# Expert routing by an eight-wide sort and match-replace, and two transposed-token buffers used in turn in a loop of two batches a pass

## The chip, the cores and the metric

The kernel runs on one core of one Trainium2 chip. The metric is device microseconds (us) of one execution; the lower the better. A core has five engines that run side by side and are tied by semaphores: TensorE (PE, with its weight loads as PEld), VectorE (DVE), ScalarE (ACT), GpSimd (POOL) and SyncE (SP, which here issues the DMAs). Each engine works through its own instructions in the order written. A matrix product is made of three passes of 32-bit matmuls (high by high, and the two crossed products of high and low parts), so each value lives as a pair `_hi`, `_lo`.

## The reference, cut to what matters

Six encoder layers run first and are not touched. Then, for each of 8 batches of 512 tokens, a banded attention and a mixture of 2 shared and 16 routed experts:

```
scores = sigmoid(x @ w_gate.T)                        # 16 experts, 4 groups of 4
group_scores = top_k(scores of a group, 2).sum()      # per group
allowed = the 2 groups of highest group_scores
masked = where(allowed, scores, -inf)
idx = top_k(masked, 4)                                # four experts of a token
w = scores[idx]; w = w / (w.sum() + 1e-6)
routed = sum over experts of w * (silu(x @ w1.T) * (x @ w3.T)) @ w2.T
out = h + routed + shared
```

## The kernel before, in words

`encoder` is followed by `experts`, which is written as a software pipeline over batches. While the experts of batch v are computed (`moe`), the attention of batch w = v + 1 (`attn`) and the start of the one after it (`more`) are laid between them. A batch has 18 slots, one for each expert (0 and 1 are the shared ones). `slots(w, v, ...)` holds the 18 slots and `end(...)` what follows them. `schedule` writes them out for each engine: once without experts (w = 0), then a hardware loop `Fori` over six values of v (w = 1 to 6), then two stretches written out straight (w = 7 with v = 6, and the last, v = 7, without attention). Every pass through the loop ends with a branch back on each engine; its values are counted with registers.

On PE, slot k is `up(v, k, 0)` and `up(v, k, 1)` (banks `ps_g`, `ps_u`: 6 matmuls of 512 columns each) and then `down(v, k - 1, 0)` and `down(v, k - 1, 1)` (bank `ps_y` or a half of `ps_s`), with pieces of attention between. `up(v, k, 0)` waits until `silu(v, k - 1)` on DVE has read `ps_g`; `down(v, 1, 0)` waits until `add_expert(v, 0, 1)` on DVE has added the last half of expert 0 into `acc`. Between them stand `tanh` and `act_high` on ACT and `act_low` on POOL.

The tokens of batch w, transposed, are made near the end of the slots of w (`yT_high` on ACT, `yT_low` on DVE) into `yT_next`, while the experts of the batch before still read `yT`. In `end`, `move(w)` copies `yT_next` to `yT`: `_hi` on ACT (L1189), `_lo` on DVE (L1339), and the first `up` of the next batch waits for `moved_hi` and `moved_lo`.

`gate(w, part)` on DVE makes the routing weights in five parts. Part 0 (sigmoid, group scores) stands in slot 16 of the batch itself. Parts 1 to 4 stand in the next batch's slots: part 1 (which groups are allowed, the masked scores `g_m`) ahead of `silu(v, 0)`, part 2 behind `times_u(v, 0)`, part 3 at the end of slot 0, part 4 at the end of slot 1, and then `add_expert(v, 0, 1)`. The weights are needed from expert 2 on. Parts 2 to 4 rank all 16 scores of a token by comparing each with each: tiles of 128x1024 elements (`g_a`, `g_b`), of which `before16` breaks ties. Every operation of `gate` waits for the one before it by the semaphore `gate_step`.

## Time and profile before

| | before |
|---|---|
| runs, median (lowest to highest) | 2906.37 us (2903.96 to 2911.9), 3 runs |
| the profiled execution, its own time | 2897.27 us |
| its span, first to last instruction | 2895.5 us |
| PE busy | 2706.2 us, 93% |
| DVE busy | 2238.1 us, 77% |
| POOL, ACT busy | 1532.3 us, 1429.5 us |
| mean granted PE clock | 0.973 |

Busy is time in which at least one instruction of the engine ran. The experts' part takes the last 1078 us of the span. A row of the trace tells when an instruction began, how long it took, and in brackets how long its engine had stood idle before it and what ended that idle time; "issue" there is idle time that no semaphore or transfer in the profile explains.

### The profile page before, as it was taken

How to read it: one execution, taken by the hardware profiler on the slowest of the kernel's cores; microseconds unless marked ns; L12 is line 12 of the kernel's file. 1: busy time of each engine (PE TensorE's matmuls, PEld its weight loads, DVE VectorE, ACT ScalarE, POOL GpSimd, SP SyncE). 2: the span in 40 equal slices, each digit the busy share in tenths (PEclk: the TensorE clock that was granted, in tenths of full speed). 3: DMA queues.
4: the chain of work that ended last, by engine and by line, in shares of the span. 5: the costliest groups of instructions: out<-in, count | busy, mean ns of one | idle time of the engine just before them, and what ended most of it. 6: DMA issues, size and time to landing. Idle time of an engine off the chain costs nothing. (4 is left out here: it accounts for less than half of the span.)

```text
span 2895.5 us, 60716 instructions
## 1 busy us (share of the span) xinstructions
PE 2706.2 (93%) x20768; PEld 2436.8 (84%) x20768; DVE 2238.1 (77%) x5394; ACT 1429.5 (49%) x3050; POOL 1532.3 (53%) x1290
## 2 busy tenths in 40 slices
PE   3999999999999999999999999569999999999989
PEld 3899989998999899989998998458887887888877
DVE  5777887788778877787778775368888888888876
ACT  2555545555555555555555553446364453636542
POOL 6555665556555655565556555545353352535432
PEclk8999999999999999999999999679999999999999
DMA  5100010001000100010000010432222212222222
GB/s 121 50 15 14 20 51 15 14 19 51 15 14 19 51 15 14 19 51 15 14 19 21 15 43 15 147 118 64 76 62 67 73 58 63 65 75 61 63 74 84
DMA packets 57391, 134.76 MB, mean 47 GB/s; under 512 B 7360, under 2 KB 22976, under 8 KB 57152
## 3 DMA queue, kind: packets, MB, share of 16 engines
q1 hardware_dynamic: 55616, 127.43, 13.5%
q0 software_dynamic: 1536, 4.20, 0.8%
q8 instruction: 143, 2.34, 0.3%
q14 instruction: 96, 0.79, 0.1%
HBM read 90.97 MB, written 15.47 MB: 37 GB/s over the span
## 5 line engine op out<-in xcount | busy, mean ns | idle before, releaser
L258 POOL TENSOR_TENSOR hid_lo<-hid,hid_hi 128x512 fp32r<-128x512 f32 x384 | 504.0, 1319 | 66.0 <-ACT hid_hi L349 62.1
L344 ACT ACTIVATE hid<-ps_hid,b 128x512 f32<-128x512 f32 x384 | 264.5, 689 | 442.5 <-PE ps_hid L36 408.0
L1094 POOL TENSOR_TENSOR e_act_lo<-e_act_f,e_act_hi 128x512 fp32r<-128x512 f32 x144 | 187.6, 1303 | 528.2 <-ACT e_act_hi L1149 524.8
L34 PE MATMUL ps_hid<-w_hi,hid_lo 128*128 128x256 f32 x1536 | 443.1, 288 | 3.0 <-POOL hid_lo L258 3.0
L36 PE MATMUL ps_hid<-w_hi,hid_hi 128*128 128x256 f32 x1536 | 435.5, 283 | 0.0
L35 PE MATMUL ps_hid<-w_lo,hid_hi 128*128 128x256 f32 x1536 | 435.3, 283 | 0.0
L280 POOL TENSOR_TENSOR rs<-ve,minus_half 128x1 f32<-128x1 f32 x192 | 131.5, 685 | 520.8 <-DVE ve L531 520.8
L34 PE MATMUL ps_hid<-h1T_hi,w_lo 128*128 128x512 f32 x768 | 309.6, 403 | 10.1 <-issue 7.7
L35 PE MATMUL ps_hid<-h1T_lo,w_hi 128*128 128x512 f32 x768 | 305.5, 398 | 0.0
L36 PE MATMUL ps_hid<-h1T_hi,w_hi 128*128 128x512 f32 x768 | 301.2, 392 | 0.0
L34 PEld LDWEIGHTS ps_hid<-w_hi,hid_lo 128*128 128x128 f32 x1536 | 295.9, 193 | 5.3 <-POOL hid_lo L258 3.5
L35 PEld LDWEIGHTS ps_hid<-w_lo,hid_hi 128*128 128x128 f32 x1536 | 295.4, 192 | 2.1
L36 PEld LDWEIGHTS ps_hid<-w_hi,hid_hi 128*128 128x128 f32 x1536 | 294.9, 192 | 0.0
L354 ACT ACTIVATE ps_s<-ps_s 128x512 f32<-128x512 f32 x192 | 113.3, 590 | 327.3 <-PE ps_s L667 327.3
L349 ACT ACTIVATE hid_hi<-hid 128x512 fp32r<-128x512 f32 x384 | 242.8, 632 | 15.1
L543 DVE SCALAR_TENSOR_TENSOR state<-x,rs,be 128x256 f32 (+1 forms) x192 | 160.5, 836 | 92.3 <-POOL rs L280 86.8
L34 PE MATMUL ps_m<-v_hi,exp_lo 128*128 128x258 f32 x768 | 220.1, 287 | 6.0 <-DVE exp_lo L476 6.0
L35 PE MATMUL ps_m<-v_lo,exp_hi 128*128 128x258 f32 x768 | 218.8, 285 | 0.0
L36 PE MATMUL ps_m<-v_hi,exp_hi 128*128 128x258 f32 x768 | 217.3, 283 | 0.0
L1166 ACT ACTIVATE e_s<-e_s,e_negmax 128x128 f32<-128x128 f32 x512 | 198.5, 389 | 29.5 <-DVE e_negmax L1297 26.7
L276 POOL TENSOR_TENSOR rs<-ve,minus_half 128x1 f32<-128x1 f32 x192 | 131.5, 685 | 144.1 <-DVE ve L492 142.2
L501 DVE SCALAR_TENSOR_TENSOR h<-x,rs,be 128x256 f32<-128x256 f32 x192 | 162.9, 849 | 53.2 <-POOL rs L276 49.8
(218 smaller groups left out, 7997.9 us busy)
## 6 DMA issues: line engine op xcount, KB each, us to landing
e_w_lo<-lower SPq DMA_DIRECT2D x144, 384.0 KB, 3.0
hraw<-state SPq DMA_DIRECT2D x48, 512.0 KB, 2.9
w_raw<-in_w SPq DMA_DIRECT2D x12, 1024.0 KB, 10.5
e_w_raw<-in_moe SPq DMA_DIRECT2D x18, 384.0 KB, 3.6
lower<-e_w_lo SPq DMA_DIRECT2D x18, 384.0 KB, 2.6
hidden<-state SPq DMA_DIRECT2D x8, 512.0 KB, 3.0
e_x<-hidden SPq DMA_DIRECT2D x8, 512.0 KB, 4.6
out<-e_acc SPq DMA_DIRECT2D x8, 512.0 KB, 5.0
```

The source lines that it names most:

```text
L34: pe.matmul(out, a[1], b[0], start=first, stop=False)
L35: pe.matmul(out, a[0], b[1], start=False, stop=False)
L36: return pe.matmul(out, a[0], b[0], start=False, stop=last)
L258: pool.tensor_tensor(hid_lo[:, f, :], hid[f % 2][:, :], hid_hi[:, f, :].bitcast(F32), ALU.subtract).then_inc(hid_lo_ready, 1)
L276: pool.tensor_tensor(rs1[:, i:i + 1], ve1[:, i:i + 1], minus_half[:, :], ALU.pow).then_inc(rs1_ready, 1)
L280: pool.tensor_tensor(rs2[:, i:i + 1], ve2[:, i:i + 1], minus_half[:, :], ALU.pow).then_inc(rs2_ready, 1)
L344: act.activation(hid[f % 2][:, :], ps_hid[f % 2][:, :], ACT.Relu, bias=b1[:, f:f + 1]).then_inc(hid_ready, 1)
L349: act.activation(hid_hi[:, f, :], hid[f % 2][:, :], ACT.Copy).then_inc(hid_hi_ready, 1)
L501: dve.scalar_tensor_tensor(out=h1[par][:, i, :], in0=x1[:, i % 2, :], scalar=rs1[:, i:i + 1], in1=be1[:, :], op0=ALU.mult, op1=ALU.add).th ...
L543: dve.scalar_tensor_tensor(out=state[:, bass.ds(at, 1), i, :].rearrange("p b d -> p (b d)"), in0=x2[:, i % 2, :], scalar=rs2[:, i:i + 1], ...
L1094: pool.tensor_tensor(lo[:, :], act_f[:, :], hi[:, :].bitcast(F32), ALU.subtract).then_inc(act_lo, 1)
L1166: m = act_e.activation(s[n % 2][:, h, :], s[n % 2][:, h, :], ACT.Exp, bias=negmax[:, n % 2, h:h + 1], accum_out=rowsum[:, n % 2, h:h + 1])
```

## The change

Three things change.

The transposed tokens get two buffer pairs, `yT[0]` and `yT[1]`, used in turn. `yT_high` and `yT_low` write buffer `par`, `up` reads buffer `1 - par`; `move`, its copies on ACT and DVE and its two semaphores are gone, and the first `up` waits for `yT_lo`.

A buffer must be known when the code is written, so the hardware loop now has three passes of two batches each, written one behind the other.

Parts 2 to 4 of `gate` rank differently. Part 2 takes the eight highest of a token's 16 masked scores (`max`, one for each of the four token tiles) and overwrites the lower four with -1. Part 3 replaces in the scores each of the four that are left by -2 (`match_replace`, four again). Part 4 makes weights of the scores that became -2. Two small memsets (`g_mark`) stand ahead of the first `max` and of the first `match_replace`. `before16` is no longer loaded, so the constants are seven loads, not eight.

```diff
-GATE_OPS = 25
-GATE_PARTS = 6, 15, 17, 19, GATE_OPS
+GATE_OPS = 30
+GATE_PARTS = 6, 15, 20, 24, GATE_OPS
...
-        yT = pair("yT", [P, KD, T])
-        yT_next = pair("yT_next", [P, KD, T])
+        yT = [pair(f"yT{i}_", [P, KD, T]) for i in range(2)]
...
-            with eng.Fori(0, BATCH - 2) as v:
-                slots(v + 1, v, True, True, True)
-                end(v + 1, v, True, True, True)
+            with eng.Fori(0, BATCH // 2 - 1) as p:
+                for i in range(2):
+                    slots(2 * p + i + 1, 2 * p + i, 1 - i, True, True, True)
+                    end(2 * p + i + 1, 2 * p + i, 1 - i, True, True, True)
...
-            def move(w):
-                wait(act_e, u_ps, 18 * w)
-                act_e.activation(yT[0][:, :, :], yT_next[0][:, :, :].bitcast(F32), ACT.Copy).then_inc(moved_hi, 1)
...
-            def move(w):
-                wait(dve, u_ps, 18 * w)
-                dve.tensor_copy(yT[1][:, :, :], yT_next[1][:, :, :].bitcast(F32)).then_inc(moved_lo, 1)
...
+                elif part == 2:
+                    dve.memset(g_mark[:, 0:1], 0.0)
+                    for i in range(TT):
+                        then(dve.max(g_best[:, i, :], g_m[:, i, :]), last=i < TT - 1)
+                    then(dve.memset(g_best[:, :, TOP:8], -1.0))
+                elif part == 3:
+                    dve.memset(g_mark[:, 1:2], 0.0)
+                    for i in range(TT):
+                        then(dve.match_replace(out=g_left[:, i, :], in_to_replace=g_best[:, i, :],
+                                               in_values=g_m[:, i, :], imm_value=-2.0), last=i < TT - 1)
                 else:
-                    ranks(g_rank[:, :, :], g_m[:, :, :], before16[:, :, :], EXPERTS, (part - 2,))
-                if part == 4:
-                    then(dve.scalar_tensor_tensor(out=g_w[:, :, :], in0=g_rank[:, :, :], scalar=float(TOP),
-                                                  in1=g_s[:, :, :],
+                    then(dve.tensor_tensor(g_w[:, :, :].rearrange("p i (g e) -> p (i g) e", e=4), four,
+                                           g_ok[:, :].unsqueeze(2).broadcast_to([P, TT * GROUPS, 4]), ALU.mult))
+                    then(dve.scalar_tensor_tensor(out=g_w[:, :, :], in0=g_left[:, :, :], scalar=-1.5,
+                                                  in1=g_w[:, :, :],
                                                   op0=ALU.is_lt, op1=ALU.mult))
...
-                        pe.wait_ge(moved_hi, v + 1)
-                        pe.wait_ge(moved_lo, v + 1)
+                        pe.wait_ge(yT_lo, 2 * v + 2)
...
-                pe.wait_ge(consts_in, 16 * 8)
+                pe.wait_ge(consts_in, 16 * 7)
```

PE before, where the body of the loop ends (the last half of `down` of expert 17) and what follows it in the program is the straight stretch of w = 7:

```order
L34 MATMUL e_ps_s<-e_w_hi,e_act_lo 128x256
L35 MATMUL e_ps_s<-e_w_lo,e_act_hi 128x256
L36 MATMUL e_ps_s<-e_w_hi,e_act_hi 128x256
L961 REGISTER_ALU
L961 COMPARE_AND_BRANCH
L34 MATMUL e_ps_g<-e_yT_hi,e_w_lo 128x512
L35 MATMUL e_ps_g<-e_yT_lo,e_w_hi 128x512
L36 MATMUL e_ps_g<-e_yT_hi,e_w_hi 128x512
```

PE of the change, at the end of the first of the two batches of a pass (ISA is an instruction that sets or waits by a register):

```order
L34 MATMUL e_ps_s<-e_w_hi,e_act_lo 128x256
L35 MATMUL e_ps_s<-e_w_lo,e_act_hi 128x256
L36 MATMUL e_ps_s<-e_w_hi,e_act_hi 128x256
L1512 ISA
L944 REGISTER_ALU
L34 MATMUL e_ps_g<-e_yT__hi,e_w_lo 128x512
L35 MATMUL e_ps_g<-e_yT__lo,e_w_hi 128x512
L36 MATMUL e_ps_g<-e_yT__hi,e_w_hi 128x512
```

There is no branch between these two batches; the pass of two batches ends as the body did before, with a REGISTER_ALU and a COMPARE_AND_BRANCH.

DVE before, parts 2 to 4 of `gate` in the straight stretch of w = 7, from `times_u(v, 0)` (L1353) to `add_expert(v, 0, 1)` (L1368):

```order
L1353 SCALAR_TENSOR_TENSOR e_act_f<-e_th,e_ps_u 128x512
L1391 TENSOR_TENSOR e_g_a<-e_g_m 128x1024
L1392 TENSOR_TENSOR e_g_b<-e_g_m 128x1024
L1394 TENSOR_TENSOR e_g_b<-e_g_b,e_before 128x1024
L1395 TENSOR_TENSOR e_g_a<-e_g_a,e_g_b 128x1024
L1345 SCALAR_TENSOR_TENSOR e_th<-e_th,e_ps_g 128x512
L1353 SCALAR_TENSOR_TENSOR e_act_f<-e_th,e_ps_u 128x512
L1368 SCALAR_TENSOR_TENSOR e_acc<-e_ps_y,e_weight,e_h 128x256 x2
L1281 TENSOR_TENSOR e_vw<-e_ps_p,e_bv 128x16x16 x4
L1397 TENSOR_REDUCE e_g_rank<-e_g_a 128x64
L1424 SCALAR_TENSOR_TENSOR e_g_w<-e_g_rank,e_g_s 128x64
```

DVE of the change, the same stretch in the second batch of a pass of the loop (MAX and MATCH_REPLACE work on one token tile each; L1343 is `times_u`, L1335 `silu`):

```order
L1343 SCALAR_TENSOR_TENSOR e_act_f<-e_th,e_ps_u 128x512
L1410 MEMSET e_g_mark 128x1
L1412 MAX e_g_best<-e_g_m 128x8 x4
L1373 REGISTER_ALU
L1413 MEMSET e_g_best 128x4x4
L1373 REGISTER_ALU
L1416 MEMSET e_g_mark 128x1
L1418 MATCH_REPLACE e_g_left<-e_g_best,e_g_m 128x16 x4
L1373 REGISTER_ALU
L1334 REGISTER_ALU
L1335 SCALAR_TENSOR_TENSOR e_th<-e_th,e_ps_g 128x512
```

Four operations of 128x1024 ahead of `silu(v, 1)` have become eleven small ones; the fifth large one, the reduction of part 4, has become a product of 128x64.

## Rows read from the trace of the kernel before

**Rows 1.** Part 1 of the page: engine, busy us (share) xinstructions.
```profile
PE 2706.2 (93%) x20768; PEld 2436.8 (84%) x20768; DVE 2238.1 (77%) x5394; ACT 1429.5 (49%) x3050; POOL 1532.3 (53%) x1290
```

**Rows 2.** Busy time by stretch, two looped batches: length, busy (xcount) by engine, PEclk, DMA.
```profile
2308.80:2436.48 127.68, 120.77 (x1144) 104.24 (x1145) 104.97 (x223) 61.98 (x190) 53.11 (x43) 0.97 0.21 66
2436.48:2561.76 125.28, 118.45 (x1144) 101.61 (x1145) 104.25 (x223) 61.97 (x190) 53.12 (x43) 1.00 0.22 67
```

**Rows 3.** Waits of 1960 to 2880 us: us in total, times, longest.
```profile
PE e_ps_g L34 <- issue: 13.1, 5, 3.0
```

**Rows 4.** PE in order of time at the first branch back: start, duration, [idle before].
```profile
2055.80 0.38 PE L34 MATMUL e_ps_y<-e_w_hi,e_act_lo 128*128 128x256 f32 x1 [1.20 <-POOL e_act_lo L1094]
...
2060.00 0.49 PE L34 MATMUL e_ps_g<-e_yT_hi,e_w_lo 128*128 128x512 f32 x1 [2.52 <-issue]
...
2078.95 0.39 PE L34 MATMUL e_ps_y<-e_w_hi,e_act_lo 128*128 128x256 f32 x1 [0.49 <-DVE e_acc L1368]
```

**Rows 5.** PE at the second and the fourth branch back.
```profile
2183.12 0.38 PE L34 MATMUL e_ps_y<-e_w_hi,e_act_lo 128*128 128x256 f32 x1 [1.18 <-POOL e_act_lo L1094]
...
2206.48 0.39 PE L34 MATMUL e_ps_y<-e_w_hi,e_act_lo 128*128 128x256 f32 x1 [0.49 <-DVE e_acc L1368]
...
2436.48 0.38 PE L34 MATMUL e_ps_y<-e_w_hi,e_act_lo 128*128 128x256 f32 x1 [1.18 <-POOL e_act_lo L1094]
...
2459.47 0.39 PE L34 MATMUL e_ps_y<-e_w_hi,e_act_lo 128*128 128x256 f32 x1 [0.49 <-DVE e_acc L1368]
```

**Rows 6.** PE where the loop has ended and straight code follows.
```profile
2687.26 0.38 PE L34 MATMUL e_ps_y<-e_w_hi,e_act_lo 128*128 128x256 f32 x1 [1.18 <-POOL e_act_lo L1094]
...
2688.78 0.40 PE L34 MATMUL e_ps_g<-e_yT_hi,e_w_lo 128*128 128x512 f32 x1
...
2706.57 0.36 PE L34 MATMUL e_ps_y<-e_w_hi,e_act_lo 128*128 128x256 f32 x1 [0.58 <-DVE e_acc L1368]
```

**Rows 7.** DVE at the first branch back: the copy of move, and what follows it.
```profile
2055.07 1.16 DVE L1339 CAST e_yT_lo<-e_yT_next_lo 128x1024 fp32r<-128x1024 f32 x1
2056.89 0.88 DVE L1368 SCALAR_TENSOR_TENSOR e_acc<-e_ps_y,e_weight,e_acc 128x256 f32<-128x256 f32 x2 [0.67 <-PE e_ps_y L36]
```

**Rows 8.** ACT there: its next operation behind its own copy.
```profile
2062.14 0.60 ACT L1144 ACTIVATE e_th<-e_ps_g 128x512 f32<-128x512 f32 x1 [6.88 <-PE e_ps_g L36]
```

**Rows 9.** DVE in the last batch: parts 2 to 4 of gate, from first to last.
```profile
2812.91 1.22 DVE L1391 TENSOR_TENSOR e_g_a<-e_g_m 128x1024 f32<-128x1024 f32 x1
...
2818.91 0.69 DVE L1345 SCALAR_TENSOR_TENSOR e_th<-e_th,e_ps_g 128x512 f32<-128x512 f32 x1
...
2821.07 1.21 DVE L1397 TENSOR_REDUCE e_g_rank<-e_g_a 128x64 f32<-128x1024 f32 x1
...
2823.39 0.87 DVE L1368 SCALAR_TENSOR_TENSOR e_acc<-e_ps_s,e_weight,e_h 128x256 f32<-128x256 f32 x2
```

**Rows 10.** PE in the last batch, slots 2 and 3.
```profile
2819.74 0.47 PE L34 MATMUL e_ps_g<-e_yT_hi,e_w_lo 128*128 128x512 f32 x1 [2.73 <-DVE e_th L1345]
...
2824.31 0.39 PE L34 MATMUL e_ps_s<-e_w_hi,e_act_lo 128*128 128x256 f32 x1 [0.87 <-DVE e_acc L1368]
```

**Rows 11.** DVE, small operations of gate: the dearest, and two others.
```profile
2800.06 0.55 DVE L1403 RECIPROCAL e_g_s<-e_g_e 128x64 f32<-128x64 f32 x1
...
2810.65 0.22 DVE L1417 TENSOR_TENSOR e_g_m<-e_g_s,e_g_ok 128x64 f32<-128x64 f32 x1
2810.91 0.22 DVE L1419 TENSOR_TENSOR e_g_m<-e_g_m,e_g_okm 128x64 f32<-128x64 f32 x1
```

**Rows 12.** A looped batch: DVE's silu of expert 1.
```profile
2071.81 0.69 DVE L1345 SCALAR_TENSOR_TENSOR e_th<-e_th,e_ps_g 128x512 f32<-128x512 f32 x1
```

**Rows 13.** The same batch: PE's up of expert 2.
```profile
2075.56 0.40 PE L34 MATMUL e_ps_g<-e_yT_hi,e_w_lo 128*128 128x512 f32 x1
```

**Rows 14.** The experts' start: SP's loads of before4 and before16.
```profile
1828.58 0.91 SPq L994 DMA_DIRECT2D e_before<-in_before  x2
```

**Rows 15.** The experts' start: PE's first product, and what it waited for.
```profile
1837.14 0.80 PE L34 MATMUL e_ps_s<-e_xT_hi,e_wq_lo 128*128 128x512 f32 x1 [10.42 <-DMA e_bo<-in_bo]
```

More of the change, by code:

```diff
@@ L850, in experts @@
         hmask, hmask2 = sb("hmask", [P, HC]), sb("hmask2", [P, HALF_C])
-        before4, before16 = sb("before4", [P, 4, 4]), sb("before16", [P, 16, 16])
+        before4 = sb("before4", [P, 4, 4])
         bq, bk = sb("bq", [P, KD]), sb("bk", [P, KD])
@@ L1122, in begin @@
                 pool.wait_ge(hmask2_ready, 1)
-            schedule(pool, begin, slots, lambda w, v, attn, moe, more: None)
+            schedule(pool, begin, slots, lambda w, v, par, attn, moe, more: None)
         @block.scalar
@@ L1194, in gate_exp_of, with slots @@
                 act_e.activation(g_e[:, :, :], ps_gate, ACT.Exp, scale=-1.0).then_inc(gate_exp, 1)
-            def slots(w, v, attn, moe, more):
+            def slots(w, v, par, attn, moe, more):
                 for k in range(SLOTS):
@@ L1222, in slots @@
                             xT_high(w + 1, 1)
-            def end(w, v, attn, moe, more):
-                if attn:
-                    move(w)
             def begin():
@@ L1231, in begin @@
                 xT_high(0, 1)
-            schedule(act_e, begin, slots, end)
+            schedule(act_e, begin, slots, lambda w, v, par, attn, moe, more: None)
         @block.vector
@@ L1383, in then, with ranks @@
                         dve.wait_ge(gate_step, GATE_OPS * w + done[0])
-                def ranks(out_, scores_, before, size, which=(0, 1, 2)):
-                    g = g_a[:, :, 0:size, 0:size]
-                    e = g_b[:, :, 0:size, 0:size]
+                def ranks(out_, scores_, before, size):
+                    g, e = g_a[:, :, :, :], g_b[:, :, :, :]
                     other = scores_.unsqueeze(2).broadcast_to([P, TT, size, size])
                     own = scores_.unsqueeze(3).broadcast_to([P, TT, size, size])
-                    if 0 in which:
-                        then(dve.tensor_tensor(g, other, own, ALU.is_gt))
-                        then(dve.tensor_tensor(e, other, own, ALU.is_ge))
-                    if 1 in which:
-                        then(dve.tensor_tensor(e, e, before.unsqueeze(1).broadcast_to([P, TT, size, size]), ALU.mult))
-                        then(dve.tensor_tensor(g, g, e, ALU.max))
-                    if 2 in which:
-                        then(dve.tensor_reduce(out_, g, AX_X, ALU.add))
+                    then(dve.tensor_tensor(g, other, own, ALU.is_gt))
+                    then(dve.tensor_tensor(e, other, own, ALU.is_ge))
+                    then(dve.tensor_tensor(e, e, before.unsqueeze(1).broadcast_to([P, TT, size, size]), ALU.mult))
+                    then(dve.tensor_tensor(g, g, e, ALU.max))
+                    then(dve.tensor_reduce(out_, g, AX_X, ALU.add))
                 four = g_s[:, :, :].rearrange("p i (g e) -> p (i g) e", e=4)
@@ L1433, in gate, with slots @@
                 assert done[0] == GATE_PARTS[part], done[0]
-            def slots(w, v, attn, moe, more):
+            def slots(w, v, par, attn, moe, more):
                 for k in range(SLOTS):
@@ L1485, in slots, with end @@
                         gate(v, k + 3)
-            def end(w, v, attn, moe, more):
+            def end(w, v, par, attn, moe, more):
                 if moe:
                     add_expert(v, SLOTS - 2, 1, attn)
-                if attn:
-                    move(w)
-                if moe:
                     add_expert(v, SLOTS - 1, 0, attn)
-                if moe:
                     add_expert(v, SLOTS - 1, 1, attn)
@@ L1509, in _, with up @@
         def _(pe):
-            def up(v, e, which):
+            def up(v, par, e, which):
                 hi, lo = w_hi[:, e, :], w_lo[e % 3]
@@ L1651, in turn_y, with logits @@
                 turn(y, j, ps_yT).then_inc(yT_ps, 1)
-            def logits(w):
+            def logits(w, par):
                 pe.wait_ge(yT_lo, 2 * w + 2)
@@ L1697, in slots, with end @@
                         down(v, k - 1, 1, attn)
-            def end(w, v, attn, moe, more):
+            def end(w, v, par, attn, moe, more):
                 if more:
```

47 lines of the change are left out of this document (24 added, 23 removed).

## The prediction

> **What bounds the kernel now.** The first view is part 1 of the page: PE is busy for 93% of the span, the next engine for 77% [rows 1]. So an edit counts only where PE stands idle or runs slowly, and time taken from DVE counts only where PE waits for DVE. The second view is the busy time by stretch, cut at the first `down` of expert 17 of each batch: a looped batch takes 125.3 to 127.7 us, of which PE is busy 118 to 121 [rows 2]. The reader is to see how little is left: some 5 to 7 us of idle time a batch. The third view is the waits, which say where it is. The largest of PE's in the looped part has no partner: 13.1 us of "issue" in five waits ahead of the first matmul into `ps_g` [rows 3]. There are five branches back among six passes, so I looked at each in order of time. The routing's own waits show in the same view in order of time, and are taken up below.
>
> **The branches.** At the first branch back PE ends its last matmul of the batch near 2057.5 and starts the next batch at 2060.00, after 2.52 us of "issue" [rows 4]. That gap is not all of the cost. Take two fixed points in the program, the first `down` of expert 17 and the first `down` of expert 1 of the next batch, with the same matmuls between them. At this branch they are 2078.95 - 2055.80 = 23.15 us apart [rows 4]; at the second 23.36 and at the fourth 22.99 [rows 5]. Where the loop has ended and the same code stands straight, they are 2706.57 - 2687.26 = 19.31 apart, and `up` of expert 0 starts at 2688.78, right behind the last `down`, with no idle time printed [rows 6]. So a branch costs 3.7 to 4.05 us, 3.84 at the first: the gap, and slower matmuls behind it.
>
> The change has three passes of two batches, so two of the five branches stay and three go. The ones that go are the first, the third and the fifth. The term is 3 x 3.84 = **11.5 us**, with 3 x 3.68 = 11.0 and 3 x 4.05 = 12.2 as its ends. The cost is read from the same kernel's straight code, so it does not rest on a theory of the gap; what it does rest on is that a branch, and not the place in the pipeline, makes it.
>
> **The buffers.** The removed copies are worth nothing of themselves. On DVE the copy takes 1.16 us (2055.07 to 2056.23), and behind it DVE stands idle for 0.67 until PE has made `ps_y` [rows 7]; what hides it is PE's own last `down`. Without that cover it would be 1.16 a batch. On ACT the next operation waits 6.88 us for PE [rows 8].  The new wait of the first `up`, for `yT_lo`, is met in slot 15 of the batch before, and nothing queues behind it.
>
> **The routing in the seven batches with attention.** Part 4 stands ahead of `add_expert(v, 0, 1)`, for which PE waits before `down` of expert 1: 0.49 us in the looped batches, 0.58 in the straight one [rows 4 to 6]. In the last batch part 4 runs from 2821.07 to 2823.39, 2.32 us, of which the large reduction is 1.21 [rows 9]. One product of 128x64 takes its place, 0.26 from start to start [rows 11]. So part 4 shrinks by about 1.0, more than the 0.49 to 0.58 that PE waits, and this does not depend on the price of the new operations, since between them and part 4 DVE must wait for PE's attention values in any case. The term is 6 x 0.49 + 0.58 = **3.5 us**; its ends are 0, if DVE is late for another reason, and 3.5.
>
> Parts 2 and 3 hide behind PE in these batches: `silu` of expert 1 ends at 2072.50 [rows 12] and PE asks for it at 2075.56 [rows 13], 3.06 us later. Making it earlier gains nothing.
>
> **The routing in the last batch.** Here no attention stands between, and it shows: PE waits 2.73 us for `silu` of expert 1 and 0.87 for `add_expert` [rows 10]. Parts 2 and 3 took 2812.91 to 2818.91, 6.0 us [rows 9]. PE was ready at 2819.74 - 2.73 = 2817.01. The new parts hold eleven operations, none of which the trace of before shows in this form. The nearest rows are the small ones of `gate`, a token tile of 16 values being smaller than any of them: 0.26 from start to start for 128x64, and at the dear end a reciprocal of 0.55 [rows 11]. I take 0.22 each, 2.4 us; `silu` then ends at 2812.91 + 2.4 + 0.69 = 2816.0, a microsecond ahead of PE. The dear end is 8 x 0.58 + 3 x 0.22 = 5.3 us, `silu` at 2818.9, a wait of 1.9, and a gain of 0.8 instead of 2.7. The second wait goes with part 4 (1.0 shorter) and with the earlier `silu`. The two waits are 3.6 together; I take **3.3**, with 0.8 and 3.6 as ends.
>
> A rule speaks against my price. The row that is nearest, 0.22 us for a small operation of 128x64 [rows 11], prices one instruction. The Trainium skill, Vector Engine (DVE) Microarchitecture Reference, section "The match/index hardware and the swap-based sort pattern", has a separate load of the eight values ahead of each match-replace, so each of the four would be two instructions. By that rule parts 2 and 3 would take four steps more, an estimate of 2.4 + 0.9 = 3.3 us, and `silu` would end at 2816.9, still just ahead of 2817.01; the sum would be the same by both.
>
> **The load of `before16`.** SP issues two loads in 0.91 us [rows 14], and PE's first product waits for the last constant issued behind them [rows 15]. One load less brings that forward by 0.46; I take **0.5**, with 0 as the other end, since weights are loaded there too.
>
> **The sum.** 11.5 + 3.5 + 3.3 + 0.5 = 18.8 us off the profiled execution's own 2897.27, that is 2878.5. The runs of before have a median of 2906.37, 9.1 above the profiled execution, and spread over 8 us; the same saving from the median gives **2887.6**, and that is the number forecast. With the low ends of all terms the saving is 11.0 + 0 + 0.8 + 0 = 11.8, with the high ends 12.2 + 3.5 + 3.6 + 0.5 = 19.8. A measurement of this kernel can tell about 0.3%, 8.7 us, from no change.
>
> **The rivals.**
>
> *The gap stays.* Its place would be the boundary of batches, not the branch: code or weights for the next batch come late there whatever stands between. For it: the profile names no releaser, and all five gaps lie at the same place. Against it: the boundary behind the loop, with the same work, has none [rows 6]. Then 11.5 are missing: 18.8 - 11.5 = 7.3, 2899.1, no change that can be told. 0.07.
>
> *The clock.* Of two looped batches with the same matmuls, one took 127.68 at a mean granted clock of 0.97, the other 125.28 at 1.00 [rows 2]: 2.4 us for a while at 1.2 instead of 2.4 GHz that the branch does not explain, since both begin with one. Batches start at other times after the change, and it may strike more of them. With four more of these, 18.8 - 9.6 = 9.2, 2897.2, at the edge of what can be told. Against it: less idle time on PE should not make it more frequent. 0.10, of which I give 0.06 to faster and 0.04 to the same.
>
> *The sort is dear, and the kernel slower.* One mechanism: `max` and `match_replace` on DVE take so long that `silu` of expert 1 is late for PE in every batch, and the experts behind it on DVE with it. The point from which it decides: parts 2 and 3 may take 6.0 + 3.06 = 9.1 us before a looped batch waits at all [rows 9, 12, 13]. At X us for both parts the loss is 7 (X - 9.1) + (X - 6.0) against sure gains of 15.5. They meet at X = 10.6, about 1.3 us for each of the eight. At 1.5 us each, X = 12.7: 25.2 + 6.7 - 15.5 = 16.4 us slower, 2922.8. For it: two operations that no row shows, with a chain of semaphores between them. Against it: a whole 128x1024 takes 1.22 [rows 9], and 16 values are a sixty-fourth of that. 0.03.
>
> *As forecast*, with the saving between its low and high ends: 0.80.
>
> **How the numbers follow.** The likeliest case gives 2887.6, and alone it would lie in 2883 to 2895, the ends of its terms and 2 to 3 us for the median's own spread. Faster by over 0.3%: 0.80 + 0.06 = 0.86. Within 0.3%: 0.07 + 0.04 = 0.11. Slower: 0.03. The range takes in the first two rivals and a shift of the median by a few us, as its own spread allows: 2879 to 2899.
>
> **What would show it.** Of five gaps of "issue" ahead of `up` of expert 0 two are left, before w = 3 and w = 5; the three others read like the boundary behind the loop, 19.3 us between the two points and less the 0.58. PE's wait of 0.49 before `down` of expert 1 is gone in all seven. In the last batch the waits of 2.73 and 0.87 are gone or under 1 together. DVE is busy for less by some 5 us a batch, and by the copy. No PE wait is left for `yT`. Wrong would be: a gap in the middle of a pass; gaps at the two branches left that are longer than 3.0; new operations above 0.6 us; more stretches at the lower clock.

## The result: 25 us off the median, more than forecast

| | before | change |
|---|---|---|
| runs beside each other, median (lowest to highest) | 2905.91 us (2903.63 to 2916.18) | 2880.57 us (2877.01 to 2882.98), 6 runs |
| ratio, 95% interval | | 0.9905 [0.9888, 0.9922] |
| the profiled execution, its own time | 2897.27 us | 2881.84 us |
| its span | 2895.5 us | 2880.0 us |
| mean granted PE clock | 0.973 | 0.972 |

The forecast was 2887.6, in a range of 2879 to 2899. The direction was right. The saving, 25.3 us by the medians and 27.6 by the ratio, is larger than the 18.8 forecast, and by the ratio it lies just outside the range (2906.37 x 0.9905 = 2878.8). The two profiled executions differ by only 15.4. So three numbers ask for a reason: 18.8, 25 and 15.4. The account by slots below gives 21.1 where all work is at the full clock.

Part 1 of the page after, beside [rows 1]: DVE has lost 50 us of work, PE has the same.

```profile
PE 2707.2 (94%) x20768; PEld 2442.6 (85%) x20768; DVE 2188.0 (76%) x5474; ACT 1424.0 (49%) x3042; POOL 1531.9 (53%) x1290
```

PE's waits in the experts' part: first before, then after (us in total, times, longest). The line "issue" is that of [rows 3].

```profile
PE e_ps_g L34 <- issue: 13.1, 5, 3.0
PE e_ps_y L34 <- POOL e_act_lo L1094: 9.8, 8, 2.4
PE e_ps_y L34 <- DVE e_acc L1368: 9.4, 19, 0.6
...
PE e_ps_g L34 <- DVE e_th L1345: 4.3, 3, 2.7
PE e_ps_s L34 <- DVE e_acc L1368: 3.7, 7, 1.0
```
```profile
PE e_ps_y L34 <- POOL e_act_lo L1096: 11.0, 8, 2.4
PE e_ps_g L34 <- issue: 5.3, 2, 2.7
...
PE e_ps_y L34 <- DVE e_acc L1358: 3.5, 7, 0.5
PE e_ps_s L34 <- DVE e_acc L1358: 1.4, 4, 0.5
...
PE e_ps_g L34 <- DVE e_th L1335: 1.0, 1, 1.0
```

Three of the five gaps without a releaser are gone. The waits of `e_ps_y` for `e_acc` went from 19 to 7: twelve fewer in this stretch. Six of the twelve are the waits in slot 2 that the prediction had counted (its seventh lies just ahead of 1960 us); the other six, of 0.48, stand in slot 3, and it had not counted them. The seven that are left, 0.49 each, stand in slot 11 in both kernels.

PE after, at the first boundary of batches (inside a pass) and at the second (a branch back), in order of time, beside [rows 4] and [rows 5]:

```profile
2058.71 0.38 PE L34 MATMUL e_ps_y<-e_w_hi,e_act_lo 128*128 128x256 f32 x1 [1.18 <-POOL e_act_lo L1096]
...
2060.23 0.40 PE L34 MATMUL e_ps_g<-e_yT__hi,e_w_lo 128*128 128x512 f32 x1
...
2077.23 0.28 PE L34 MATMUL e_ps_y<-e_w_hi,e_act_lo 128*128 128x256 f32 x1
...
2180.66 0.38 PE L34 MATMUL e_ps_y<-e_w_hi,e_act_lo 128*128 128x256 f32 x1 [1.18 <-POOL e_act_lo L1096]
...
2185.07 0.49 PE L34 MATMUL e_ps_g<-e_yT__hi,e_w_lo 128*128 128x512 f32 x1 [2.71 <-issue]
...
2203.39 0.28 PE L34 MATMUL e_ps_y<-e_w_hi,e_act_lo 128*128 128x256 f32 x1
```

Inside a pass the two fixed points of the prediction are 2077.23 - 2058.71 = 18.52 us apart, at the branch 2203.39 - 2180.66 = 22.73. So a branch costs 4.2 here, and the wait of 0.49 in front of `down` of expert 1 is gone at both.

Busy time by stretch after, cut as [rows 2]: a batch that starts inside a pass, one behind a branch, one inside a pass again.

```profile
2058.71:2180.66 121.95, 119.07 (x1144) 103.19 (x1145) 97.79 (x232) 61.41 (x189) 52.99 (x43) 0.99 0.22 68
2180.66:2306.70 126.04, 120.39 (x1145) 104.55 (x1145) 98.28 (x232) 61.47 (x189) 52.97 (x43) 0.97 0.22 67
2306.70:2429.36 122.66, 119.22 (x1156) 103.22 (x1156) 98.39 (x235) 61.26 (x189) 53.02 (x43) 1.00 0.22 68
```

DVE after in the last batch, parts 2 and 3 of `gate` and the `silu` behind them, beside [rows 9]:

```profile
2801.61 0.17 DVE L1412 MAX8 e_g_best<-e_g_m 128x8 f32<-128x16 f32 x1
2801.64 0.06 DVE L1410 MEMSET e_g_mark<- 128x1 f32 x1
2801.70 0.31 DVE L1412 MAX8 e_g_best<-e_g_m 128x8 f32<-128x16 f32 x3
2802.09 0.07 DVE L1413 MEMSET e_g_best<- 128x16 f32 x1
2802.20 0.09 DVE L1418 MATCH_VALUE_LOAD e_g_left<-e_g_best,e_g_m 128x8 f32 x1
...
2802.70 0.16 DVE L1418 MATCH_REPLACE8 e_g_left<-e_g_best,e_g_m 128x16 f32<-128x16 f32 x1
2803.41 0.69 DVE L1335 SCALAR_TENSOR_TENSOR e_th<-e_th,e_ps_g 128x512 f32<-128x512 f32 x1 [0.54 <-ACT e_th L1146]
```

Parts 2 and 3 take 2802.86 - 2801.61 = 1.25 us where the prediction took 2.4. DVE now waits 0.54 for ACT before `silu` of expert 1.

### The profile page after: what moved, and what is told of

It reads as the page before. It is cut to its first block and busy times, and to the rows that moved or that the text cites. A ratio compares the mean times of both kernels' runs of the same rounds, so it can differ in the third digit from the quotient of the medians.

```text
span 2880.0 us, 60697 instructions
## 1 busy us (share of the span) xinstructions
PE 2707.2 (94%) x20768; PEld 2442.6 (85%) x20768; DVE 2188.0 (76%) x5474; ACT 1424.0 (49%) x3042; POOL 1531.9 (53%) x1290
```

## The experiments

"Slot k" is the time from `up(v, k, 0)` to `up(v, k + 1, 0)` on PE, worked out from the first matmuls into `ps_g`. Medians stand beside before's in the same group of runs.

### Which part brings what: e_before, e_pair, e_gate, e_flat

Before's median here is 2903.64. e_before is before, unchanged.

> The kernel before, unchanged, profiled and timed once more. Measured for the change: about 27 us saved by the ratio of all runs, 25 by the medians, but only 15.4 between the two profiled executions (2897.27 and 2881.84). Theory A (the execution read for the prediction was a short one of its kernel): a new profile has a span nearer to 2904 than to 2895.5, and the extra 6 to 9 us lie in stretches at the lower granted clock, in the encoder or in the looped batches, at more or other places than before. Theory B (the timed executions differ from a profiled one by something that no profile shows): the new profile again reads 2895 to 2898 while the timed runs stay at 2904 to 2908. The ratio to the kernel before should be 1.000 within 0.002 either way.

Measured 2904.33, ratio 1.0003 [0.999, 1.0016]; its profiled execution took 2898.47, again some 6 us under the median, near the figure of Theory B.

e_pair has the buffers and the loop of three passes, and the old routing:

```diff
-            with eng.Fori(0, BATCH - 2) as v:
-                slots(v + 1, v, True, True, True)
...
+            with eng.Fori(0, BATCH // 2 - 1) as p:
+                for i in range(2):
+                    slots(2 * p + i + 1, 2 * p + i, 1 - i, True, True, True)
```

> Only the buffers and the loop of three passes of two batches; the routing ranks all 16 scores as before, and the load of before16 is back. By the prediction's terms: 3 branches x 3.84 = 11.5 us saved, ratio 0.9960, and PE's waits of 0.49 before down of expert 1 and of 2.73 and 0.87 in the last batch stay as they were. Rival (the two parts of the change share the 27 us otherwise than the terms do, the loop carrying the missing 6 to 8 us): 18 to 20 us saved, ratio 0.993 to 0.9935.

Measured 2889.91, ratio 0.9951 [0.9934, 0.9968]: 13.7 us, by the interval 9 to 19. Its two gaps are 2.44 and 2.46.

e_gate has the new routing alone, with the old loop and the copies:

```diff
+                        then(dve.max(g_best[:, i, :], g_m[:, i, :]), last=i < TT - 1)
...
+                        then(dve.match_replace(out=g_left[:, i, :], in_to_replace=g_best[:, i, :],
```

> Only the new routing (sort of eight, match and replace) and the load of before16 left out; the loop has six passes of one batch and the copies of move stay. By the prediction's terms: 3.5 + 3.3 + 0.5 = 7.3 us saved, ratio 0.9975. Since the experts' start showed no gain in the profile of the change (117.03 us against 117.04 up to the first up), 6.8 is likelier. Rival (the routing carries the missing 6 to 8 us, for example by leaving PE busier and the clock up): 13 to 15 us saved, ratio 0.995. All five gaps of issue should be there.

Measured 2891.62, ratio 0.9955 [0.994, 0.997]: 12.0 us, not 7, by the interval 9 to 17. The two ratios multiply to 0.9906, that of the change, so within these intervals the parts add. The 11.5 of the branches lies inside e_pair's interval, the 7.3 of the routing outside e_gate's: it is the routing that was mis-sized.

e_flat is the change with its six looped batches written out:

```diff
-            with eng.Fori(0, BATCH // 2 - 1) as p:
-                for i in range(2):
-                    slots(2 * p + i + 1, 2 * p + i, 1 - i, True, True, True)
...
+            for v in range(BATCH - 2):
+                slots(v + 1, v, (v + 1) % 2, True, True, True)
```

> The change with the six batches written out one behind the other on PE, DVE, ACT and POOL, no loop on these engines. If a branch costs what the boundary behind the loop says, the two that the change still has go too: 2 x 3.84 = 7.7 us off the change's 2880.6, about 2873, ratio to the kernel before 0.9885 if the change itself is at 0.9905. Rival (the gap belongs to the boundary of passes for another reason, or straight code of six batches is fetched more slowly): no gain over the change, 2880 or more, with idle time of issue inside the batches.

Measured 2857.8 (2856.21 to 2861.45), ratio 0.9841 [0.9819, 0.9863], 22.8 us below the change by the medians (18.6 by the two ratios), where 7.7 was expected, and the fastest version beside e_all_flat. In its trace six batches of seven take 119.2 to 119.3 us from `up` to `up` and none has a spell at the lower clock in slot 16. By the slots, two branches at 4.1 are 8.2 of the gain; some 7 are spells that the change's trace has and this one has not; 2.0 is a wait in slots 12 and 15 that is told below; and about 6 are slots that are a little shorter in every batch (slot 1 9.86 for 10.03, slot 3 5.41 for 5.59, slot 15 4.74 for 4.93, slot 17 8.65 for 8.99).

### Where the routing's gain lies: e_pad4, e_pad23

Both are e_gate with work of the old size put back; before's median is 2905.89. e_pad4 puts one unused reduction (128x1024, 1.21 us) at the head of part 4; e_pad23 puts two at the head of part 2 and two at the head of part 3. The diff is that of e_pad4; e_pad23 has the same operation in the other places.

```diff
+                    then(dve.tensor_reduce(g_rank[:, :, :].rearrange("p i e -> p (i e)"),
+                                           h2[:, :, :].rearrange("p i (e s) -> p (i e) s", s=16), AX_X, ALU.add))
```

> e_gate (new routing alone, loop as before) with one more operation on DVE at the head of part 4: a reduction of 128x1024 elements (1.21 us) whose result is not used. Part 4 is then as long as before the change, parts 2 and 3 stay short. Theory A (part 4 is what PE waits for in the seven batches with attention): slot 2 of a looped batch, from one up to the next, goes back from 7.03 to 7.79 us, in the last batch the 2.73 stays away, and the time is 6 to 8 us above that of e_gate (2891.6), 2898 to 2900. Theory B (the early silu of parts 2 and 3 is what helps these batches): slot 2 stays at 7.03 and the time within 2 us of e_gate. Slot 3 (5.59 with the new routing, 5.95 before) is open: if it goes back too, it hangs on part 4, if not, on where the code stands.

> e_gate with four more operations on DVE, two at the head of part 2 and two at the head of part 3, each the same unused reduction of 128x1024 elements (4.9 us together), so that parts 2 and 3 take as long as before the change (6.1 us) while part 4 is short. Theory A (they hide behind PE where attention stands between): slots 1 to 3 of a looped batch are as in e_gate (9.74, 7.03, 5.59 or 5.95), and only the last batch goes back, from 78.7 to about 81.5 us; the time is 2 to 4 us above that of e_gate. Theory B: the looped batches go back too, 2899 or more.

e_pad4: 2899.79, ratio 0.9975 [0.996, 0.9989]. PE's waits from 1960 to 2895, e_gate first, then e_pad4:

```profile
PE e_ps_y L34 <- DVE e_acc L1370: 3.4, 7, 0.5
```
```profile
PE e_ps_g L34 <- issue: 17.2, 5, 4.1
...
PE e_ps_y L34 <- DVE e_acc L1370: 8.0, 13, 0.8
```

One reduction in part 4 brings six waits back, those of slot 2, which is 8.05 us instead of 7.03 (7.79 before the change: e_pad4's part 4 has one small operation more, 0.26). Slot 3 does not come back: it stays at 5.59, where before has 5.95. So what slot 3 gained does not hang on how long part 4 is. Beside it the branch gaps are longer (17.2 against e_gate's 14.4), which the reduction does not explain by itself. e_pad23: 2897.49, 0.9972 [0.996, 0.9983]. Its slots 1, 2 and 3 of a looped batch stay at 9.74, 7.03 and 5.59, and its last batch, from the first `up` to PE's last matmul, takes 83.71 instead of 78.7 (0.45 of it at a lower granted clock, 0.71, in slot 2). So in the batches with attention the length of part 4 counts and that of parts 2 and 3 does not; in the last one it is parts 2 and 3.

### The branches: e_three, e_flat_old

e_three is before with two passes of three batches; the copies stay. e_flat_old is before, all written out.

```diff
-            with eng.Fori(0, BATCH - 2) as v:
...
+            with eng.Fori(0, 2) as p:
+                for i in range(3):
+                    slots(3 * p + i + 1, 3 * p + i, True, True, True)
```
```diff
-            with eng.Fori(0, BATCH - 2) as v:
+            for v in range(BATCH - 2):
```

> The kernel before with its loop of two passes of three batches: old routing, one token buffer with the copies of move, one branch back instead of five, values still counted in registers. Theory A (a branch costs 4.1 us, the copies nothing): 4 x 4.1 = 16.4 us less than before, about 2888, and the boundaries inside a pass are as short as those of e_pair: slot 17 8.98 and slot 0 4.21 us. If the copies were on the path, these boundaries would be longer by up to 1.2 us each.

> The kernel before with its six looped batches written out: no branch and no register in them, old routing, the copies of move kept. e_flat saved 23 us over the change where two branches account for 8, so straight code saves more than the branches. Theory A (waits counted by registers cost PE some 1.3 us a batch, and the fall of the clock in slot 16, 2.1 us with what it does to slot 17, comes only with them): 5 x 4.1 + 6 x 1.3 + about 5 falls x 2.1 = 39 us less than before, about 2866, and slot 16 at 7.77 us in every batch. Theory B (the clock stayed up in e_flat because of the new routing or the buffers): slot 16 at 9.3 us in some batches, and 28 us less, 2876.

e_three: 2880.56 (2880.09 to 2882.57), ratio 0.9918 [0.9897, 0.9939], with one "issue" wait of 2.7. The boundaries inside a pass, copies and all, read slot 17 8.99 and slot 0 4.20, as in e_pair (8.99 and 4.21): the copies cost nothing. Four branches gone are 4 x 4.1 = 16.4, but 25 are measured between the medians (18 to 30 by the interval); the two profiled executions, 2897.27 and 2880.42, are 16.9 apart. e_flat_old: 2873.41, ratio 0.9894 [0.9873, 0.9915], nearer to the rival's figure; slot 16 takes 9.34 to 9.36 in three of its batches, so such spells come without a loop too.

### What the encoder's loops cost: e_all_flat

e_flat with the two loops of the encoder written out too.

```diff
-                with eng.Fori(0, 3) as p:
+                for p in range(3):
...
-            with eng.Fori(0, LAYERS - 1) as l:
+            for l in range(LAYERS - 1):
```

> e_flat with the encoder's two nested loops written out as well, on all engines but SP: no branch back anywhere on PE, DVE, ACT and POOL. The trace of before shows only 7.7 us of issue on PE ahead of the encoder's first products and a granted clock that falls four times for 3.4 us in the encoder, so the encoder's branches are cheap: 3 to 10 us less than e_flat (2857.8), about 2851. Rival (straight code of 12000 matmuls is fetched no faster than the loops run): no gain, 2856 to 2860.

2857.18 (2856.19 to 2859.07), 0.9844 [0.9828, 0.986]: no gain that can be told from e_flat.

### Why before's profile is faster than its median: e_look1 to e_look3

Before unchanged, one profiled execution each.

> The kernel before, one more look. Both profiles of it so far were of executions 6 to 7 us under the median of their kernel (2897.3 and 2898.5 against 2904 to 2906), while the profiles of kernels with fewer branches lie within 1 to 3 us of theirs. In the ten branches of the two profiles the gap was 2.51 to 3.00 us; in the fifteen of e_gate, e_pad4 and e_pad23 four were 3.84 to 4.07, and such a branch cost 20.2 us from slot 17 to slot 0 instead of 17.5. Theory A (ordinary executions of before hold dear branches and more falls of the clock in slot 16): if this look is of an execution of 2902 or more, it shows one to three gaps near 4 us, or slot 16 at 9.3 us in four or more of the seven batches. Theory B (the extra time of ordinary executions lies elsewhere, in the encoder): the experts' part as in the two profiles, and the start of the experts later than 1819.

> The same look again: a third sample of where an ordinary execution of before differs. Theory A: gaps near 4 us or slot 16 at 9.3 us account for the time over 2897 within 2 us. Theory B: they do not.

> The same look again, a fourth sample. Theory A: gaps near 4 us or slot 16 at 9.3 us account for the time over 2897 within 2 us. Theory B: they do not.

2898.3, 2901.88 and 2898.55. No branch gap is above 3.02, and each time slot 16 is lengthened in the same three batches, the second, the fifth and the seventh. These executions are nearly copies of each other, so they decided nothing. The longest of them has one spell more, in slot 2 of its last batch, which takes 7.04 where before's took 5.39.

### Shifting everything behind one point: e_shift3, 6, 9, 12, 20

Before, with N matmuls of 128x512 at the end of the stretch without experts, just ahead of the loop. What they write is overwritten.

```diff
+                if not moe:
+                    pe.wait_ge(w_hi_ready, 1)
+                    pe.wait_ge(lo_in[0], 16)
+                    pe.wait_ge(yT_lo, 2)
+                    for _ in range(12):
+                        pe.matmul(ps_g[:, :], w_hi[:, 0, 0:P], xT[0][:, 0, :], start=True, stop=True)
```

> The kernel before, with 3 matmuls of 128x512 added on PE into the bank ps_g ahead of the first up of the first batch of experts (what they write is overwritten; the output is unchanged). They cost 0.7 to 1.2 us by themselves (0.21 to 0.40 each) and start every batch behind them that much later. Theory A, the spells at the lower granted clock near slot 16 depend on where in time a batch starts: the batches in which slot 16 takes 9.3 instead of 7.8 us change from the second and fifth (and one more), their number changes to anything from 1 to 6, and the traced execution moves by 2 us for each beside the matmuls' own time. Theory B, they depend on the code that runs: the same batches, three falls, 2898 to 2900 traced.

> As with 3 extra matmuls, but 6 of them: 1.3 to 2.4 us of their own. Theory A: another set of batches with slot 16 at 9.3 us than with 3 or without, and a traced time that leaves the line of before plus the matmuls by 2 us for each fall more or less. Theory B: falls at the same batches, 2899 to 2901 traced.

> As with 3 extra matmuls, but 9 of them: 1.9 to 3.6 us of their own. Theory A: the count of falls differs from that of at least one of the kernels with 3 and 6, and the medians of the timed runs lie closer to each other than the traced ones. Theory B: the same three falls, 2900 to 2902 traced, and timed medians that rise by the matmuls' own time, 2906 to 2909.

> As with 3 extra matmuls, but 12 of them: 2.6 to 4.8 us of their own, the longest shift of the four. Theory A: some of the four kernels lie with their traced execution at their timed median or above it, as no traced execution of before did (2897 to 2902 against 2904 to 2906). Theory B: all four lie 5 to 8 us under their timed medians, since the missing time is not in these falls.

> The kernel before with 20 extra matmuls at the place where the four kernels before had 3 to 12 (their output is overwritten). Nine of them took 3.61 us, so 20 take 8.0. Theory A, place of the code: behind each branch back PE stops a second time where a block of instructions ends, and the extra code moves that point towards the branch target: with 6, 9 and 12 extra it lies 6, 3 and 0 matmuls behind the target, five gaps of 28.9 us with 12. With 20 the end of the block has passed the target, so the gaps are 2.5 to 3.0 again, 13 to 14 us in all, and the time is 2905 + 8 = 2911 to 2915, below that of 12 extra (2926.8) though more work is done. Theory B, the gap grows with the number of extra matmuls: gaps above 5.6 and a time above 2930.

| extra matmuls | median (before beside it) | profiled | gaps of "issue" into `ps_g` and `ps_u` | batches of seven with slot 16 lengthened |
|---|---|---|---|---|
| 0 (five traces) | 2903.6 to 2905.9 | 2897.3 to 2901.9 | 13.1 (before) | 2, 3, 3, 3, 3 |
| 3 | 2901.2 (2905.22) | 2904.59 | 13.3 | 4 |
| 6 | 2911.84 (2905.22) | 2911.93 | 14.1 + 6.3 | 5 |
| 9 | 2920.92 (2905.22) | 2918.38 | 23.1 | 6 |
| 12 | 2926.76 (2905.22) | 2924.92 | 28.9 | 5 |
| 20 | 2906.51 (2905.85) | 2906.72 | 12.8 | 3 |

The expectation was a few tenths of a us to 5 us, for the matmuls themselves. What came is a second stop behind the branch. PE at the first branch back, with 6, 9, 12 and 20 extra matmuls:

```profile
2064.42 0.79 PE L34 MATMUL e_ps_g<-e_yT_hi,e_w_lo 128*128 128x512 f32 x1 [3.02 <-issue]
...
2066.72 0.63 PE L36 MATMUL e_ps_g<-e_yT_hi,e_w_hi 128*128 128x512 f32 x1
2068.42 0.50 PE L34 MATMUL e_ps_u<-e_yT_hi,e_w_lo 128*128 128x512 f32 x1 [1.07 <-issue]
```
```profile
2061.44 0.67 PE L34 MATMUL e_ps_g<-e_yT_hi,e_w_lo 128*128 128x512 f32 x1 [2.51 <-issue]
2061.91 0.63 PE L35 MATMUL e_ps_g<-e_yT_lo,e_w_hi 128*128 128x512 f32 x1
2062.34 0.63 PE L36 MATMUL e_ps_g<-e_yT_hi,e_w_hi 128*128 128x512 f32 x1
2064.24 0.80 PE L34 MATMUL e_ps_g<-e_yT_hi,e_w_lo 128*128 128x512 f32 x1 [1.27 <-issue]
```
```profile
2068.00 0.80 PE L34 MATMUL e_ps_g<-e_yT_hi,e_w_lo 128*128 128x512 f32 x1 [5.62 <-issue]
```
```profile
2066.92 0.52 PE L34 MATMUL e_ps_g<-e_yT_hi,e_w_lo 128*128 128x512 f32 x1 [2.61 <-issue]
```

With 6 extra matmuls the second stop lies six matmuls behind the branch target, with 9 it lies three behind, with 12 none: the two stops have become one of 5.6. Three matmuls more ahead of the loop bring it three matmuls nearer. By the same step it would lie twelve matmuls behind the target with none. In before's trace, at the one branch behind which the granted clock stayed at 1.00, the thirteenth matmul (2443.83) does have 0.13 of "issue" ahead of it, and in e_three's 0.57. With 20 it is gone, and the kernel is 20 us faster than with 12 although it does more. So it is the place of the loop's code that sets the price of a branch back: from one stop of 2.5 us to two, here 5.6. All expectations for 6 to 12 had missed this; that for 20 and the next one were made with it. For 20 the gaps came as expected, and the median lies 4 to 8 us below the expected one.

### Is the change exposed to it: e_after12

The change with 12 extra matmuls at the same place (the same diff as above).

> The change with the 12 extra matmuls at the same place, 4.8 us by themselves. Its PE code ahead of the loop is that of before, instruction for instruction, so by the place of the code (Theory A) the two branches that it keeps show gaps of 5.4 to 6.6 us instead of 2.5 to 2.7, 3.2 to 3.6 more each: 2880.6 + 4.8 + 6.8 = 2892, 2889 to 2895. By the branch's cost as a constant (Theory B) it is 2880.6 + 4.8 = 2885.4, 2883 to 2888, and the gaps stay.

2889.31 (2885.5 to 2891.43), ratio to before without extra matmuls 0.9936 [0.992, 0.9953]. Its waits from 1960 to 2895:

```profile
PE e_ps_g L34 <- issue: 11.5, 2, 6.0
```

Two gaps of 5.95 and 5.57 where the change has 2.71 and 2.56. By place of code the sum was 2892, by a constant price 2885.4; the gaps are as forecast, the median lies between the sums and inside the first one's bounds. Before with the same shift took 2926.76, so with this layout the same change is worth 37 us.

## Why the prediction was right, and where it was wrong

**The branches** (11.5 us forecast): the mechanism held. Two gaps are left, at the places named, and the boundaries inside a pass read like the straight one. Slots 17, 0 and 1 are 8.99, 4.21 and 10.20 inside a pass of e_pair and 11.66, 5.82 and 9.74 at a branch of before, 3.8 more, and with the old routing slot 3 takes 5.95 behind a branch and 5.59 inside a pass. That is 4.1 for each (slot 5 gives 0.08 back), 12.3 for three; the 0.36 of slot 3 in it comes by a stop of DVE that is told below. The slower matmuls of slot 0 are a lower granted clock: 0.71 to 0.74 in that slot behind four of before's five branches. But this is not what the branch costs. Behind the fourth the clock stayed at 1.00, and slots 0 and 1 took 5.12 + 10.26 = 15.38, only 0.2 less than the 5.82 + 9.74 behind the first. What was not seen is that this price is not a constant of the machine: the shifted kernels show it between one stop and two, set by where the loop stands in the instruction stream. Before and the change had the cheap place. On why there are stops the Trainium skill, Runtime: NRT & Kernel Launch, section "Instruction fetch mechanics", says that instructions come in blocks fetched one after the other, and that a taken branch to a block that is not held waits for its fetch. The walk of the second stop with the shift agrees with it, if the second stop is where the target's block ends; with 12 matmuls the target would then stand at that end. By the same section of the Trainium skill PE has room for 2048 instructions; the 1144 matmuls and 1145 weight loads of a batch [rows 2] are, as an estimate, more than that, so the target would no longer be held. That a shorter body goes without a stop no run here shows.

**The copies** (0): right, by e_three beside e_pair.

**The routing in the seven batches with attention** (3.5): this is the step that failed. I had added up the printed wait at one place, 0.49, and let everything behind it stand. PE in a looped batch from the `down` of expert 1, second half, to `down` of expert 2, second half; before, then after:

```profile
2082.64 0.28 PE L34 MATMUL e_ps_y<-e_w_hi,e_act_lo 128*128 128x256 f32 x1
...
2088.49 0.39 PE L34 MATMUL e_ps_y<-e_w_hi,e_act_lo 128*128 128x256 f32 x1 [0.48 <-DVE e_acc L1368]
```
```profile
2080.79 0.28 PE L34 MATMUL e_ps_y<-e_w_hi,e_act_lo 128*128 128x256 f32 x1
...
2086.28 0.39 PE L34 MATMUL e_ps_y<-e_w_hi,e_act_lo 128*128 128x256 f32 x1
```

Two things were left out. The first is the size of the wait itself: slot 2 gained 0.76, not 0.49. Before, the last matmul of `up` starts at 2078.08 and `down` of expert 1 at 2078.95 [rows 4], 0.87 later. After, these are 2077.00 and 2077.23, 0.23 apart. That is 0.64, since the printed wait counts only from the end of a matmul of 0.39, while without a wait the next one starts before that end. The matmuls behind the wait also start more slowly: to the next half of `down` (2082.64) it is 3.69 us before and 3.56 after. In e_gate, which has the new routing alone, slot 2 goes from 7.79 to 7.03 in six batches and from 7.85 to 7.03 in the seventh: 6 x 0.76 + 0.82 = 5.4 us, and e_pad4 shows that these hang on part 4.

The second had no term at all: PE waited again, 0.48, before the second half of `down` of expert 2; from 2082.64 to there it was 5.85, and is 5.49. Slot 3 so goes from 5.95 to 5.59 in six batches, 2.2 us. What is late there is not the routing. It is a stop of DVE's own ahead of `add_expert(v, 2, 0)`, which the profile puts down to nothing. DVE in slot 3 of the second looped batch, before, and then e_pair inside a pass, with the same old routing:

```profile
2086.41 0.69 DVE L1353 SCALAR_TENSOR_TENSOR e_act_f<-e_th,e_ps_u 128x512 f32<-128x512 f32 x1
2087.57 0.88 DVE L1368 SCALAR_TENSOR_TENSOR e_acc<-e_ps_y,e_weight,e_acc 128x256 f32<-128x256 f32 x2 [0.46 <-issue]
```
```profile
2082.48 0.69 DVE L1343 SCALAR_TENSOR_TENSOR e_act_f<-e_th,e_ps_u 128x512 f32<-128x512 f32 x1
2083.27 0.88 DVE L1358 SCALAR_TENSOR_TENSOR e_acc<-e_ps_y,e_weight,e_acc 128x256 f32<-128x256 f32 x2
```

The stop of 0.46 to 0.48 stands in all six looped batches of before and behind the branches of e_pair and e_three. It is absent inside their passes (0.10 is left), in e_gate, in the change, in e_pad4 and e_pad23, although each of them has parts of the old length, and in e_flat_old. In the trace's records it lies between two instructions of DVE's sequencer that set registers for the waits ahead of `add_expert`: the second follows 0.45 us behind the first in before, and 0.09 in e_pair inside a pass. So it goes with the loop and with the code around it, not with the work of the routing. What sets it no run shows; that it is of the same kind as PE's second stop is a guess. So the new kernel gained 7.5 us in these slots, not 3.5, and only 5.4 of it came by the mechanism that was forecast.

**The routing in the last batch** (3.3): from the first `up` to PE's last matmul 83.25 to 78.7 us, 4.5. The bound of 3.6 was itself too low, for the first of these reasons: both waits cost more than they print. Slot 1 went from 7.74 to 4.28 and slot 2 from 5.39 to 4.31. Together 7.5 + 4.5 = 12.0, and e_gate measured 12.0; with an interval of 9 to 17 the agreement to a tenth is luck.

**The price of the new operations** (2.4 for both parts): 1.25. MAX8 takes 0.17 and steps of 0.1 or less, since the four follow one another without a gap; a match-replace is a load of 0.08 and a replacement of 0.16, 0.15 a pair. The rule that was weighed, two instructions for each match-replace, is what the trace shows (MATCH_VALUE_LOAD ahead of each MATCH_REPLACE8); as said, both prices gave the same sum.

**The load of `before16`** (0.5): 0 by the rows. PE's first product comes sooner after the start of this part, and the first `up` does not: it is 117.0 us behind the start in both traces. It waits for weights.

**A wait that was not foreseen.** In the change, and in none of its two halves, PE waits ahead of `turn_y` (L1547) in all six looped batches: for `e_oT_lo` in slot 12 of three of them, which takes 8.35 instead of 8.01, and for `e_y` in slot 15 of the three others, 5.28 instead of 4.93; 2.0 us in all.

```profile
PE e_ps_x L1547 <- DVE e_y L1323: 1.3, 3, 0.5
PE e_ps_x L1547 <- DVE e_oT_lo L1302: 0.9, 3, 0.3
```
```profile
DVE e_acc L1358 <- issue: 1.1, 3, 0.4
```

The last line, from DVE's waits in the change, is again a stop that nothing in the profile explains. It stands in slot 12 of the three batches; in the three others DVE starts `times_u` of slot 14 0.35 late, with PE on time. So a stop on DVE left slot 3 with this change and one came elsewhere.

**The sum.** The two halves do not add in full: three of the six gains of 0.36 in slot 3 are those that the branches already brought, 1.1 us. So 12.3 + 12.0 - 1.1 - 2.0 = 21.2 us. Taken directly, the eight batches with slots 16 and 17 put at their length at the full clock are 952.0 us before and 930.9 after: 21.1. Of the 18.8 forecast, the routing's terms are short by 4.0 and 1.2 and the branches' by 0.8; the unforeseen wait, the overlap and the 0.5 of `before16` take 3.6 back.

**The clock**, a rival with 0.10: it is there, in part, and hides in the profiled executions. Slot 16 before the change, in the first and in the second looped batch (length, busy, granted clock, DMA share, GB/s), and after it in the third and the fourth:

```profile
2040.56:2048.33 7.77, 7.77 (x58) 1.00 0.15 53
2166.02:2175.32 9.30, 9.30 (x59) 0.82 0.14 42
```
```profile
2290.39:2299.75 9.36, 9.36 (x58) 8.72 (x57) 7.74 (x16) 3.20 (x6) 2.70 (x2) 0.82 0.14 42
2412.20:2419.97 7.77, 7.77 (x58) 7.24 (x57) 7.04 (x16) 2.65 (x6) 1.90 (x2) 1.00 0.18 53
```

PE works without idle time in all four; only the granted clock differs. With what follows in slot 17 such a spell costs some 2.3 us at a branch of before, 1.1 to 1.8 in the change. In before's profile two batches have it, 4.6 us over the eight; in that of the change five, and a longer slot 17 in the seventh, 8.6 us. Its encoder took 1.6 longer (the experts start at 1819.09 instead of 1817.47). 21.1 - 4.0 - 1.6 = 15.5, and the spans differ by 15.5. So the profiled executions are told in full. How many batches are hit is not set by the loop's own code: it is 2 or 3 in five executions of before, and 3 to 6 where a few matmuls stand ahead of the loop. What sets it stays open.

**The base.** I let the saving stand on the median, and the median of before lies 3 to 9 us above its profiled executions. That is not the profiling: with 3, 6 and 20 extra matmuls the profiled execution lies at the median or above it. It is where this kernel's executions fall. Between the medians the change saves 25.3, 4 more than its slots give at the full clock (by the interval of the ratio 23 to 33); e_three saves 25 (18 to 30) where its four branches give 16.4. Both would follow if before's unprofiled executions held more or longer spells at the lower clock than the profiled ones (before's runs spread over 8 to 21 us, the four of e_three over 2.5), but no trace of such an execution exists, and it stays open. Open too is why 20 extra matmuls, 8.0 us by the row of nine, cost 0.7 in the median; slot 0 of the first batch, which in its trace runs at the full clock, gives back some 1.8 of it (4.08 for 5.87).

## What to carry to other kernels

A wait that goes is worth more than is printed: here 0.76 for 0.49. Take its price from the distance of two fixed points with and without it, as was done for the branch. Count all waits for the same partner, and for each ask on that partner's own rows why it is late: six of them here hung on a stop of DVE that had nothing to do with the edited work, and such a stop can move when the code changes. A branch back over a long body is a price to be read from the trace of that build, since code put ahead of the loop can double it; look for a second stop a few matmuls behind the target, and write the loop out if its cost matters (here 22.8 us between the medians, of which the branches themselves are 8.2). Where the difference between two profiled executions and that between the medians disagree, look for stretches with equal work at two granted clocks, and take the account by slots.

## What the runs showed of the hardware

- The stop at a branch back on PE was 2.4 to 3.0 us in all 30 gaps of before's five traces and e_shift20's; with the loop's code in the worst of the places tried it was 5.4 to 6.6. Four gaps of 3.8 to 4.1 came in e_gate and e_pad4, which have before's PE code; why is open.
- DVE had a stop of 0.46 to 0.48 us ahead of the same instruction in each of before's six looped batches, and of 0.10 or none there when the code around it changed (e_pair inside a pass, e_gate, e_flat_old).
- A matmul wait printed as 0.49 cost PE 0.76 in its slot (7.79 to 7.03).
- MAX8 on 128x16 takes 0.17 us and four in a row 0.4; MATCH_VALUE_LOAD 0.08 and MATCH_REPLACE8 0.16, 0.15 a pair. Ranking 16 values by comparing each with each took 6.0 us in the same place [rows 9].
- The same slot of 58 matmuls took 7.77 or 9.36 us with no idle time at a granted clock of 1.00 or 0.82.
